# Moving shared down products among the expert pairs, with first pairs in router buffers and half as many clears

### What is the reference?

```python
x = x + jnp.tanh(g_xattn[0]) * attention(layernorm(x), ctx_768)
...
topk_idx, topk_w = _router(layernorm(x), gate_w, e_bias)
combine = zeros((T, N_EXPERTS)).at[arange(T)[:, None], topk_idx].add(topk_w)
h = _relu2(jnp.einsum('th,eih->tei', x, up_w))
h = h * combine[:, :, None]
moe_out = jnp.einsum('tei,ehi->th', h, down_w)
shared = _relu2(x @ shared_up_w.T) @ shared_down_w.T
return moe_out + shared
```

### What does the change do?

Of the shared expert only blocks 0 to 2 keep their down products between the router and the pairs, and block 2's are put earlier, between the rank products and the counts. The eight tile products of blocks 3 and 4 go to the front of the list of tasks spread among the pairs, which now has 28 tasks from pair 1 to pair 105 in place of 20 from pair 2 to pair 97. The up products of blocks 3 and 4 stand a few lines lower among the table products. Block 3's hidden values therefore stay in `h_odd`, and the transposed rows of the first pairs lie in `picked` and `hot`, the router's buffers, for 6 pairs in place of 8; pair 6 waits for the last block's scatters of its buffer. `pause` is called after every second routed scatter, and after every second pair.

```diff
@@ -52,11 +52,11 @@
 C_UP = C_DST + TB * TOPK
 PAUSE = 320
 R_ID, R_W, R_TO, R_BASE, ROW = D, D + TOPK, D + 2 * TOPK, D + 3 * TOPK, D + 3 * TOPK + 2
-GAP = 5
+GAP, FULL = 5, 3
 DVE_NORM = tuple(t for t in range(10, NT) if t % 4 in (2, 3))
 ACT_NORM = tuple(t for t in range(10, NT) if t % 4 in (0, 1))
 ROW_0 = DUMMY - TOPK * N_TOK
-EARLY, EARLY_PAIRS = 8, 8
+EARLY, EARLY_PAIRS, XT_EARLY = 8, 8, 6
 SEG_END = (EARLY, EARLY, 12, 16, 20, 24, 28, 30, 31, NT)
 NSEG = len(SEG_END)
 NTAB = -(-NSEG // 4)
@@ -70,7 +70,8 @@
 STORED = sum(p + 13 < N_PAIRS for p in PART_LOAD)
 N_EARLY, N_LAST = len(PART_LOAD), NT - SEG_END[6]
 ROWS_T, UP, DOWN = 1, 3, 5
-SHARED_STEP = {2 + 5 * i: i for i in range(8 * (NBLK - GAP) - TB)}
+LATE = [(i, s) for i in range(FULL, NBLK) for s in range(8) if i >= GAP or s >= 4][:-TB]
+SHARED_STEP = {1 + 27 * k // 7: task for k, task in enumerate(LATE)}
 
 
 def flamingo_block(nc, x, ctx_t, mask, g_xattn, g_ffn, w_q, w_k, w_v, w_o, b_o, gate_t, e_bias,
@@ -138,7 +139,6 @@
         prob = [att[:, 0:NCH * P], att[:, NCH * P:2 * NCH * P], big[:, PROB_AT:Q_AT]]
         x_n2c = att[:, 0:TB * ROW].rearrange("p (t d) -> p t d", t=TB)
         prob_t = att[:, 2 * NCH * P:3 * NCH * P]
-        xt_early = h_odd[:, 0:2, :]
         xt_late = att[:, 0:1024].rearrange("p (r n) -> p r n", r=2)
         h_t = att[:, 1616:2128].rearrange("p (r n) -> p r n", r=2)
         w_up = [att[:, i:i + 512].rearrange("p (j n) -> p j n", j=2) for i in (1104, 2128)]
@@ -167,6 +167,8 @@
         hot = sb("hot", [P, TB, TOPK, NE], F32)
         picked = sb("picked", [P, TB, TOPK, NE], F32)
         relu = [hot[:, :, :, :].rearrange("p t k e -> p (t k e)")[:, 0:256], x_n1[:, 0, :]]
+        xt_early = [picked[:, :, :, :].rearrange("p t k e -> p (t k e)")[:, 0:512],
+                    hot[:, :, :, :].rearrange("p t k e -> p (t k e)")[:, 256:768]]
         y_sb = [hid_0[:, i * 512:(i + 1) * 512] for i in range(4)] + [
             hot[:, :, :, :].rearrange("p t k e -> p (t k e)")[:, 256:768],
             picked[:, :, :, :].rearrange("p t k e -> p (t k e)")[:, 0:512],
@@ -297,7 +299,7 @@
             return normed_blk(t // TB)[:, t % TB, :]
 
         def xt(p):
-            return (xt_early if p < EARLY_PAIRS else xt_late)[:, p % 2, :]
+            return xt_early[p % 2] if p < XT_EARLY else xt_late[:, p % 2, :]
 
         block = ctx.enter_context(nc.Block())
 
@@ -430,7 +432,8 @@
                 nc.gpsimd.indirect_dma_start(
                     rows, bass.IndirectOffsetOnAxis(ap=slots[:, t, k:k + 1], axis=0), normed(t), None
                 ).then_inc(s_sca[t // TB % 3], 16)
-                pause()
+                if i % 2:
+                    pause()
 
             sent = 0
             for T in range(NT):
@@ -454,7 +457,8 @@
                         parts, bass.IndirectOffsetOnAxis(ap=place[:, p // 2 % 8, p % 2 * 2 + j:p % 2 * 2 + j + 1], axis=0),
                         y_sb[p % 8][:, j * D:(j + 1) * D], None,
                         bounds_check=bound, oob_is_err=False).then_inc(s_ys[p % 8], 16)
-                pause()
+                if p % 2:
+                    pause()
 
         @block.scalar
         def _(act):
@@ -540,10 +544,8 @@
 
             def hidden_late(i, s):
                 act.wait_ge(s_up, 4 * i + s + 1)
-                if s == 0 and i == GAP:
-                    act.wait_ge(s_dn, 2 * GAP)
-                if s == 0 and i > GAP:
-                    act.wait_ge(s_dn2, 4 * (i - GAP))
+                if s == 0:
+                    act.wait_ge(s_dn2, 4 * (i - FULL))
                 h = h_late[:, s, :]
                 A.activation(h, ps[:, 4, :], ACT.Relu).then_inc(s_relu, 1)
                 act.drain()
@@ -599,6 +601,8 @@
 
             def save_rows_t(p):
                 act.wait_ge(s_step, ROWS_T + p)
+                if p == XT_EARLY:
+                    act.wait_ge(s_sca[1], 16 * 24 * 3)
                 A.activation(xt(p), ps[:, p % 2, :], ACT.Copy).then_inc(s_xts, 1)
 
             regs = [[act.alloc_register(f"act_exp_{i}_{j}") for j in range(4)] for i in range(2)]
@@ -632,7 +636,7 @@
                     for i in range(8):
                         act.wait_ge(s_ys[i], 32 * -(-(PART_READY[t] - i) // 8))
                 if t == 0:
-                    act.wait_ge(s_dn, 2 * GAP)
+                    act.wait_ge(s_dn2, 4)
                 if t >= 3:
                     act.wait_ge(s_fin, t - 2)
                 act.dma_start(parts_sb[t % 3].rearrange("p k d -> p (k d)"), part_tiles[t]).then_inc(s_pl[t % 3], 16)
@@ -646,8 +650,8 @@
                     copy_up(p + 2)
                 if p >= 2 and p % 2 == 0:
                     save_out(p - 2)
-                if p in SHARED_STEP and SHARED_STEP[p] % 8 < 4:
-                    hidden_late(GAP + SHARED_STEP[p] // 8, SHARED_STEP[p] % 8)
+                if p in SHARED_STEP and SHARED_STEP[p][1] < 4:
+                    hidden_late(*SHARED_STEP[p])
                 if p in PART_LOAD:
                     load_parts(PART_LOAD[p])
             for t in range(NT - N_LAST, NT):
@@ -800,7 +804,7 @@
                 V.scalar_tensor_tensor(x2, ps[:, 6 + h, :], tanh_g[:, 1:2], x2, ALU.mult, ALU.add).then_inc(s_acc, 1)
 
             def add_late(t):
-                dve.wait_ge(s_dn2, t - TB * GAP + 1)
+                dve.wait_ge(s_dn2, t - TB * FULL + 1)
                 V.scalar_tensor_tensor(x_all[:, t, :], ps[:, 5, t % 2 * D:(t % 2 + 1) * D], tanh_g[:, 1:2], x_all[:, t, :],
                                        ALU.mult, ALU.add).then_inc(s_acc2, 1)
 
@@ -938,9 +942,9 @@
             add_shared(0, 1)
             router_groups(7)
             router_select(7)
+            add_shared(1, 0)
             router_slots(7)
             router_weights(7)
-            add_shared(1, 0)
             add_shared(1, 1)
 
             dve.wait_ge(s_cnt, 1)
@@ -975,9 +979,8 @@
             V.tensor_copy(exp_i[:], ps[0:1, 5, 256:256 + N_TILES])
             dve.drain()
             V.tensor_scalar(row_i[:], tile_key[0:1, :], -1.0, None, ALU.add).then_inc(s_row, 1)
-            for i in range(2, GAP):
-                add_shared(i, 0)
-                add_shared(i, 1)
+            add_shared(2, 0)
+            add_shared(2, 1)
 
             def pick_rows(q):
                 for p in (2 * q, 2 * q + 1):
@@ -1032,8 +1035,8 @@
                     save_out(p - 2)
                 if p % 2 == 0 and p < N_PAIRS:
                     pick_rows(p // 2)
-                if p in SHARED_STEP and SHARED_STEP[p] % 8 >= 4:
-                    add_late(TB * (GAP + SHARED_STEP[p] // 8) + SHARED_STEP[p] % 4)
+                if p in SHARED_STEP and SHARED_STEP[p][1] >= 4:
+                    add_late(TB * SHARED_STEP[p][0] + SHARED_STEP[p][1] - 4)
                 for step in (2, 1, 0):
                     if p - 3 - step in PART_LOAD:
                         add_parts(PART_LOAD[p - 3 - step], step)
@@ -1266,10 +1269,11 @@
             def down_late(t):
                 if t % TB == 0:
                     pe.wait_ge(s_h, t + TB)
-                if t > TB * GAP:
-                    pe.wait_ge(s_acc2, t - TB * GAP)
+                if t > TB * FULL:
+                    pe.wait_ge(s_acc2, t - TB * FULL)
+                h = h_odd if t // TB == FULL else h_late
                 for s in range(4):
-                    ins = M(ps[:, 5, t % 2 * D:(t % 2 + 1) * D], h_late[:, s, t % TB * P:(t % TB + 1) * P], down_sh[:, s, :],
+                    ins = M(ps[:, 5, t % 2 * D:(t % 2 + 1) * D], h[:, s, t % TB * P:(t % TB + 1) * P], down_sh[:, s, :],
                             start=s == 0, stop=s == 3, skip_group_check=True)
                 ins.then_inc(s_dn2, 1)
 
@@ -1319,6 +1323,7 @@
             down(1, 0)
             ranks(7)
             down(1, 1)
+            down(2, 0)
             pe.wait_ge(s_slot, NBLK)
             for a, (s, n) in enumerate(TABLES):
                 for i in range(2):
@@ -1326,8 +1331,7 @@
                     M(ps[0:n, 4, at:at + 2], run[:, (s + 1 - i) * NE:(s + 1 - i) * NE + n], ones_bf[:, 0:2], start=True, stop=True,
                       skip_group_check=True)
             M(ps[:, 4, 32:32 + NE], ones_bf[:], live, start=True, stop=True, skip_group_check=True).then_inc(s_cnt, 1)
-            up(3, 0)
-            up(3, 1)
+            down(2, 1)
             pe.wait_ge(s_til, 1)
             for a, (_, n) in enumerate(TABLES):
                 at = 64 + 2 * a
@@ -1336,8 +1340,8 @@
                 ins = M(ps[0:n, 4, at:at + 2], cst[0:n, C_CUM:C_CUM + n], tiles_f[0:n, a, :], start=a == 0, stop=True,
                         skip_group_check=True)
             ins.then_inc(s_cum, 1)
-            up(3, 2)
-            up(3, 3)
+            up(3, 0)
+            up(3, 1)
             for a, (_, n) in enumerate(TABLES):
                 pe.wait_ge(s_pst, a + 1)
                 M(ps[:, 5, 0:N_TILES], skip_m[0:n, a * P:(a + 1) * P], inside[0:n, a, 0:N_TILES], start=a == 0,
@@ -1346,11 +1350,10 @@
```

(9 more changed lines are left out.)

### What does the profiler show before the change?

How to read it: one execution, slowest core, us unless ns; L and a number is a source line. 1 busy time by engine, 2 the same in 40 slices (tenths; PEclk the granted TensorE clock), 3 DMA queues, 4 the chain that set the end, 5 groups by cost and what they waited for, 6 DMA issues and landing times.

```text
span 846.5 us, 17916 instructions
## 1 busy us (share of the span) xinstructions
PE 733.5 (87%) x5420; PEld 614.5 (73%) x5420; DVE 512.4 (61%) x1744; ACT 437.9 (52%) x1331; POOL 583.8 (69%) x781
## 2 busy tenths in 40 slices
PE   5888999898999999889899787888897987898777
PEld 4777887777778777756568676777676877776665
DVE  1765476867586868665613444444476867777674
ACT  1356656675767676625224554444555544565430
POOL 1264436868587878788886677676676777777782
PEclk9999999999999999999999999999999999999999
DMA  9900001432122224336594555455688888979665
GB/s 306 316 2 2 2 2 61 145 114 94 60 95 75 89 79 145 121 123 257 167 292 135 165 162 165 134 167 163 200 270 282 288 278 273 299 256 285 199 184 188
DMA packets 77662, 140.54 MB, mean 166 GB/s; under 512 B 13686, under 2 KB 60033, under 8 KB 77056
## 3 DMA queue, kind: packets, MB, share of 16 engines
q1 hardware_dynamic: 50896, 63.26, 24.7%
q0 software_dynamic: 19968, 52.34, 16.8%
q10 hardware_dynamic: 6704, 23.80, 9.0%
HBM read 73.80 MB, written 69.73 MB: 170 GB/s over the span
## 4 chain that ended last, share of the span: by engine, by line
PE 62%; DVE 13%; ACT 7%; DVEq 6%; issue 6%; another core or an unknown queue 5%; DMA 1%; ACTq 1%
PE ps L1392 10%; PE ps L1377 10%; PE ps L1365 6%; PE ps L1178 5%; PE ps L1242 4%; PE ps L1254 4%; PE ps L1079 3%; PE ps L1189 3%; PE ps L1129 3%; PE ps L1165 2%; PE ps L1272 2%; ACT att L509 2%; PE ps L1100 2%; PE ps L1263 2%
## 5 line engine op out<-in xcount | busy, mean ns | idle before, releaser
L1392 PE MATMUL ps<-big,att 128*128 x448 | 126.4, 406 | 61.0 <-DVE hid L1013 13.2
L453 POOL DMA_INDIRECT token_parts<-hid,place x112 | 112.2, 1001 | 53.7 <-issue 23.9
L602 ACT ACTIVATE att<-ps 128x512 f32<-128x512 f32 x104 | 62.0, 596 | 167.4 <-PE ps L1365 91.7
L430 POOL DMA_INDIRECT routed_rows<-x_n,slots x120 | 121.6, 1013 | 36.9 <-issue 19.2
L1392 PEld LDWEIGHTS ps<-big,att 128*128 128x128 f32 x448 | 79.4, 195 | 88.7 <-issue 82.0
L1377 PEld LDWEIGHTS ps<-att 128*128 128x128 f32 x832 | 115.1, 200 | 6.2
L424 POOL MEMSET bias_o<- 128x320 bf16 x304 | 118.8, 391 | 0.1
L1377 PE MATMUL ps<-att 128*128 128x128 f32 x832 | 115.1, 284 | 0.0
L615 ACT ACTIVATE att<-big 128x256 f32 x224 | 80.3, 410 | 1.2 <-issue 1.0
L1178 PE MATMUL ps<-att,big 128*64 128x128 f32 x1024 | 68.1, 281 | 7.5 <-DVE x_all L743 7.0
L509 ACT ACTIVATE att<-ps,nmax 128x154 f32<-128x154 f32 x176 | 66.0, 408 | 11.9 <-DVE nmax L729 11.8
(11 more groups left out here) (245 smaller groups left out, 1507.0 us busy)
## 6 DMA issues: line engine op xcount, KB each, us to landing
mid<-routed_rows SPq DMA_DIRECT2D x224, 138.0 KB
big<-token_parts ACTq DMA_DIRECT2D x19, 768.0 KB
x_n<-token_parts ACTq DMA_DIRECT2D x9, 768.0 KB
routed_rows<-pad_row SPq DMA_DIRECT2D x1, 4416.0 KB
routed_rows<-pad_row SPq DMA_DIRECT2D x32, 138.0 KB
big<-in_x SPq DMA_DIRECT2D x4, 1024.0 KB, 16.2
big<-in_w_moe SPq DMA_DIRECT2D x2, 2048.0 KB
big<-in_w_moe SPq DMA_DIRECT2D x1, 4096.0 KB
```

The lines of the kernel that those rows point to most:

```text
L430: nc.gpsimd.indirect_dma_start(rows, bass.IndirectOffsetOnAxis(ap=slots[:, t, k:k + 1], axis=0), normed(t), None).then_inc(s_sca[t // TB % ...
L453: nc.gpsimd.indirect_dma_start(parts, bass.IndirectOffsetOnAxis(ap=place[:, p // 2 % 8, p % 2 * 2 + j:p % 2 * 2 + j + 1], axis=0), y_sb[p ...
L602: A.activation(xt(p), ps[:, p % 2, :], ACT.Copy).then_inc(s_xts, 1)
L1392: ins = M(ps[:, 6 + p % 2, j * D:(j + 1) * D], h_t[:, p % 2, j * P:(j + 1) * P], w_exp[:, bass.ds(e, 1), 256:512].rearrange("p a n -> p (a ...
```

### What were the times without the change?

| what | value |
|---|---|
| median of three runs | 855.22 us (853.35 to 866.76) |
| the profiled execution: time | 848.64 us |
| the profiled execution: span | 846.5 us |
| TensorE matmul busy | 733.5 us (87%) |
| GpSimd busy | 583.8 us (69%) |
| VectorE busy | 512.4 us (61%) |
| ScalarE busy | 437.9 us (52%) |
| clears on GpSimd, x304 | 118.8 us, 391 ns each |
| indirect DMAs of the pairs from one group of buffers, x112 | 112.2 us, 1001 ns each |

### Did it help?

New time over old: 1.102, so slower.

The kernel after takes 940.89 us (median of 9 runs, 934.15 to 945.61) against 854.24 us for the kernel before measured beside it: the ratio is 1.102, with a 95% interval of 1.098 to 1.107. It is about 87 us slower.

The account below looks back on a forecast made before the run. TensorE was taken as the limit between the router and the first pair, with GpSimd not alone setting the pairs' pace and a DMA share of 0.90 late on. Terms: -13 + 4 - 4 = -13 us, about 842 us; range 828 to 858 us.

Parts of the forecast that it names:

- The pairs start about 13 us earlier: Between router and first pair: shared down products leave the stretch, less 4 to 5 us of row loads and 3.45 us of block 2.
- The eight added tile products are mostly absorbed in the pairs, 4 us charged: In the pairs: 13.8 us of added TensorE work mostly fits into its idle time, so only 4 us are charged.
- the terms without the clears: Whole kernel: the pairs' start about 13 us earlier, less 4 us charged for tile products added among the pairs.
- Halving the clears saves 0.11 us per scatter on GpSimd, and 4 us are credited: In the pairs: 12 us over 112 pairs if GpSimd alone set the pace; it does not, so 4 us credited.
- The earlier end of the routed scatters only keeps up with the earlier start: Routed scatters before the pairs: their earlier end only matches the pairs' earlier start, so no gain is credited for it.
- The strongest way to be not faster: In the pairs: row loads and landing scatters set the pace, a DMA limit, and added products lengthen the loop; about 856 us.

### Why was the prediction wrong?

Forecast were about 842 us in a range of 828 to 858 us; measured were 940.89 us, against 854.24 us before. The main cause is the halved clears behind the routed scatters: with that single edit the kernel before took 944.61 us against 853.39 us, and with those clears put back the kernel after took 853.07 us. A clear is not only time of GpSimd. It sets how often a scatter starts, and while scatters start every 1.39 us in place of 1.51 us, TensorE's signals reach the engines that wait for them late: VectorE starts its router step 3.4 to 6.6 us after the end of TensorE's product that releases it, in place of 0.7 to 1.5 us. The attention hands each tile from TensorE to VectorE to ScalarE and back many times, and ended at 446.9 us in place of 377.3 us.

Point by point:

- *The pairs start about 13 us earlier*, by the down products that leave the stretch, less row loads that are no longer hidden. The mechanism was right and the size a little large. With all clears put back the first pair came at 442.9 us in place of 452.4 us, 9.5 us earlier, and the row loads showed for 4.95 us, where 4 to 5 us had been estimated.
- *The eight added tile products are mostly absorbed in the pairs, 4 us charged.* This held. With all clears put back the pairs ran 362.2 us from the first pair's rows to the last pair's, against 360.0 us before, though they held 13.8 us more of TensorE work. That kernel took 0.988 (0.984 to 0.992) of the time before, some 10 us gained; the terms without the clears summed to 9 us.
- *Halving the clears saves 0.11 us per scatter on GpSimd, and 4 us are credited.* This failed in its sign. The saving is there, 0.12 us per routed scatter (1.39 against 1.51 us; in the pairs, where one clear follows two scatters, the 0.11 us are per pair), but a clear was priced as a cost of GpSimd alone. In the pairs, where the credit was given, the halved clears cost 8 to 10 us: 853.07 us with only those halved against 845.07 us with none halved. TensorE then did 825 matmuls between 480 and 640 us in place of 872, and GpSimd waited longer for the saved results (17.6 in place of 12.2 us for one group of ScalarE's). Why is not shown.
- *The earlier end of the routed scatters only keeps up with the earlier start.* This is the step that failed and made the loss: the halved clears behind the routed scatters were put at nothing, and the attention was taken for untouched. They cost 88 us (940.89 against 853.07 us with them put back), and in the traces the attention ended 69.6 us later than before the change. Nor did the scatters end earlier: the last one started at 525.8 us in place of 454.7 us, since the blocks that feed it came later. GpSimd stood idle for some 20 us between two blocks' scatters.
- *The strongest way to be not faster* was thought to be a DMA limit in the pairs, at 856 us. It was not that: most of the lost time lay in the attention, and there the DMA share was 0.24 in place of 0.23.

Three other readings of the late starts don't fit. The moved products can't be the cause, since the kernel with all of them and all clears runs at 0.988 of before. Nor need two scatters stand back to back: with a clear of half the length behind every scatter, so that they start 1.38 us apart, the kernel took 990.38 us where the one before took 900.9 us in the same series. And it is not the fetch of instructions: between 144 and 156 us VectorE, ScalarE and TensorE started late at 148.85, 148.89 and 153.18 us, and in that stretch the trace of the kernel after has packets of the scatters' queue only.

The Trainium skill, page "SBUF — State Buffer", section "Who interferes with whom", says that among the engines only the port pair that GpSimd and VectorE share causes contention, as an exclusive lock. By that rule a denser GpSimd could hold up VectorE, but not the others. In the trace ScalarE waits 38.7 us in one line without a releaser that explains it, and TensorE's weight loads 33.2 us, for a signal of TensorE's own, so that a lock of these two engines alone doesn't account for what was measured.

The trace holds the time of each semaphore update, the signal that ends a wait, and these times tell which side is late. While the scatters run beside the attention, an update by TensorE stands 3.37 us (median of 57 waits) behind the end of its product, in place of 1.04 us (64 waits) before; updates by VectorE and ScalarE stand 0.01 us behind theirs in both kernels. And the engine that waits starts at once: VectorE's router step 0.03 us behind the update at 148.82 us. So the signal is late, not the waiting engine.

What stays open is why. The profile models the ends of matmuls, so the runs don't separate a product that really ends late from a finished one whose signal is held up, nor do they show what the scatters share with either. How much of the loss came by way of the lower clock isn't separated either.

The hint was in the trace before the change: there VectorE began 0.74 to 1.46 us after TensorE's transposes while scatters ran beside the attention, and 0.04 us after them before the first scatter. A stream that already delays the others should not have been taken for one that can be sped up for nothing.

### What carries over to other kernels?

An instruction that does no useful work may be there for its time. Before thinning it out, compare how late engines start after their releasers in stretches with and without the stream that it spaces, and price the change there, not on the engine that issues it. Where the stream has slack, a faster issue has nothing to win: here GpSimd already waited for the next block's rows in the kernel before, 17.8 us in four waits between 100 and 400 us.

### What was not expected of the hardware?

- A step from 1.51 to 1.39 us between starts of indirect DMAs of 128 rows, 8%, moved a kernel by 10%; at 1.47 us it was 3 to 4%. The DMA engines were busy for about a quarter of the time in the stretch of the attention that was compared (share 0.23 before and 0.24 after, 240 to 280 us).
- Of TensorE, VectorE and ScalarE only TensorE's signals were late beside the scatters, even one to itself: the second score product of a tile ended at 145.67 us, its update stands at 153.13 us, and TensorE, which waited for it, went on at 153.18 us. Those of VectorE and ScalarE came after 0.01 us.
- With clears of 160 elements the late start behind one and the same hand-over, TensorE's transposes to VectorE, reached 13.96 us; it is 0.04 us without scatters.
- SyncE is slowed as well: its 32 issues of padding writes went from 414.1 to 435.1 us before and from 495.2 to 526.9 us in the kernel after, about 1.02 in place of 0.68 us each, both beside routed scatters. With all clears put back they took from 417.1 to 438.1 us, 0.68 us each again.
- The granted clock fell where TensorE waited: TensorE idled for 13.7 us ahead of the first rows, from 518.1 to 531.85 us, and between 520 and 540 us the clock was 0.50, the lower level (1.2 GHz). Its mean over the kernel fell from 0.976 to 0.928.
